# Routed experts computed on token rows sorted by expert instead of densely on every tile

### Which function is being tuned?

```python
router = xf @ Wg
top_logits, idx = jax.lax.top_k(router, 2)
probs = jax.nn.softmax(top_logits.astype(jnp.float32), axis=-1)
w = jnp.zeros((n, 8)).at[jnp.arange(n)[:, None], idx].add(probs)
h = jax.nn.silu(jnp.einsum('tc,ech->eth', xf, W1)) * jnp.einsum('tc,ech->eth', xf, W2)
y = jnp.einsum('eth,ehc,te->tc', h, W3, w)
hs = jax.nn.silu(xf @ Ws1) * (xf @ Ws2)
y = y + hs @ Ws3
...
x = _layernorm(x + y)
```

### What does the change do?

The dense computation of the 11 routed blocks goes. In its place there are three stages.

In the first, `in_turn` runs all layers up to the shared expert, with four tiles at different steps in one round, 11 rounds in all. The router now finds for every token and each of its two experts a place in the region of that expert in a buffer in HBM, `rows_by_expert`, and GpSimd sends the token's row of x3 there, with its weight and its destination in two more columns, by indirect transfers of 128 rows, 8 a tile. The regions are filled beforehand with rows of zero whose destination is out of bounds.

Second, `by_expert` runs over 72 blocks of 128 sorted rows, two at a time (36 duos). SyncE reads the row at which a block begins from a table into a register and loads the block; TensorE turns it, multiplies by the weights of its expert, whose column is read from the same table into a register, turns the hidden units back, and multiplies them by the down weights; VectorE weighs the sums, and GpSimd sends them back to their tokens' rows in a second buffer, `sums_by_token`, by indirect transfers. The steps of a duo are spread over four iterations, and its buffers come from a ring of 4.

Third, the two sums of each token are loaded, added to each other and to x3 with the shared expert's sum, normalized and stored, tile by tile.

The diff, cut to its core (the parts of each engine are marked, and `past[...]` is the count that a semaphore had already reached in an earlier use):

```diff
+    TOKENS = B * T_LEN
+    HALF_H = HID // 2
...
+    ROW = P + 2
+    BLOCKS = 2 * TOKENS // P + EXPERTS
+    DUOS = BLOCKS // 2
+    SENDS = 2 * SUB
...
+    x_sent = nc.dram_tensor("rows_by_expert", [EXPERTS * TOKENS + EXPERTS * P, ROW], F32, kind="Internal").ap()
+    y_sent = nc.dram_tensor("sums_by_token", [2 * TOKENS, P], F32, kind="Internal").ap()
...
+        RING = 4
+        x_block = [sb(f"x_block{n}", [P, 2, ROW]) for n in range(RING)]
...
+        def in_turn(step, counted, weighed):
+            for i in range(NT + 3):
+                def a(*names, t=i):
+                    for name in names:
+                        if 0 <= t < NT:
+                            step(t, name)
+                def b(*names):
+                    a(*names, t=i - 1)
+                def c(*names):
+                    a(*names, t=i - 2)
+                def d(*names):
+                    a(*names, t=i - 3)
+                a("x1 and bias")
+                c("c turned")
+                b("f")
+                a("x1 turned")
+                b("i")
+                a("x1 scaled", "x1 rounded")
+                d("logits")
+                b("z")
+                c("h")
+                b("o")
+                b("iz", "cell")
+                c("y turned")
+                a("q8")
+                d("up 0", "silu 0")
+                d("route 0")
+                a("dequantised")
+                c("lstm stats", "lstm power")
+                d("tanh of the route")
+                b("cell turned")
+                a("ffn stats", "ffn power")
+                d("hid 0", "hi 0")
+                c("lstm shift", "x3")
+                d("route 1", "places")
+                a("ffn shift", "x2")
+                d("up 1", "silu 1")
+                b("cell stats", "cell power")
+                d("lo 0", "down 0")
+                d("place")
+                if i == NT + 2:
+                    counted()
+                c("x3 turned", "x3T")
+                d("send 0", "send 1")
+                d("hid 1", "hi 1")
+                b("cell shift", "c_norm")
+                a("x2 turned", "x2T")
+                d("up 2", "silu 2")
+                d("send 2", "send 3")
+                d("lo 1", "down 1")
+                d("hid 2", "hi 2")
+                d("send 4", "send 5")
+                d("lo 2", "down 2")
+                d("send 6", "send 7")
+                if i == NT + 2:
+                    weighed()
+                d("yT", "yT turned", "with x3")
...
+        def by_expert(load, x_turned, products, h_turned, sums, out):
+            for i in range(DUOS + 4):
+                for step, late in ((load, 0), (x_turned, 0), (products, 1), (h_turned, 2), (sums, 3), (out, 3)):
+                    if 0 <= i - late < DUOS:
+                        step(i - late)
...
@@ SyncE @@
+            sp.wait_ge(s["table_ready"], 1)
+            for p in range(2):
+                sp.wait_ge(rows_sent[p], 16 * SENDS * NT // 2)
+            sp.wait_ge(s["yl_ps"], NT)
+            def load(d):
+                if d >= RING:
+                    sp.wait_ge(sums_sent[d % RING], 32 * (d // RING))
+                for j in range(2):
+                    row = sp.value_load(table_i[0:1, 0, 2 * d + j:2 * d + j + 1], min_val=0, max_val=EXPERTS * TOKENS + (EXPERTS - 1) * P)
+                    sp.dma_start(x_block[d % RING][:, j, :], x_sent[bass.ds(row, P), :]).then_inc(in_r[d % RING], 16)
+            nothing = lambda d: None
+            by_expert(load, nothing, nothing, nothing, nothing, nothing)
...
+            def load_two(t):
+                if t >= 3:
+                    sp.wait_ge(s["two_summed"], past["two_summed"] + t - 2)
+                for half in range(2):
+                    rows = y_sent[half * TOKENS + t * TILE:half * TOKENS + (t + 1) * TILE, :]
+                    sp.dma_start(y_two[t % 3][:, half, :, :], rows.rearrange("(s p) e -> p s e", p=P)).then_inc(in_r[t % 3], 16)
...
@@ ScalarE @@
+            def x_turned(d):
+                act.wait_ge(s["xe_ps"], past["xe_ps"] + d + 1)
+                if d > 1:
+                    act.wait_ge(s["ge_ps"], past["ge_ps"] + d - 1)
+                nc.scalar.activation(xe_hi[d % 2][:], ps_xe[:, 0:2 * P], ACT.Copy).then_inc(s["xehi_ready"], 1)
+            def products(d):
+                act.wait_ge(s["ge_ps"], past["ge_ps"] + d + 1)
+                if d > 1:
+                    act.wait_ge(s["hide_ready"], past["hide_ready"] + d - 1)
+                nc.scalar.activation(silu_e[d % 2][:], pairs_of_banks[d % 2][:, :, 0:HID], ACT.Silu).then_inc(s["silue_ready"], 1)
+            def h_turned(d):
+                act.wait_ge(s["he_ps"], past["he_ps"] + d + 1)
+                if d > 1:
+                    act.wait_ge(s["ye_ps"], past["ye_ps"] + d - 1)
+                nc.scalar.activation(he_hi[d % 2][:], ps_he[d % 2][0:HALF_H, :], ACT.Copy).then_inc(s["hehi_ready"], 1)
...
@@ GpSimd @@
+                elif name.startswith("send"):
+                    k = int(name[-1])
+                    if k == 0:
+                        pool.wait_ge(s["dest_ready"], past["dest_ready"] + t + 1)
+                        pool.wait_ge(s["place_ready"], past["place_ready"] + 2 * t + 2)
+                        pool.wait_ge(s["x3_copied"], past["x3_copied"] + t + 1)
+                        if t == 0:
+                            pool.wait_ge(s["padded"], 16 * (EXPERTS + 1))
+                    half, n = k % 2, k // 2
+                    nc.gpsimd.indirect_dma_start(x_sent[:, :], bass.IndirectOffsetOnAxis(place[p][:, half, n:n + 1], 0),
+                                                 x3_rows[p][:, half, n, :], None).then_inc(rows_sent[p], 16)
...
+            def out_sent(d):
+                pool.wait_ge(s["ye_ready"], past["ye_ready"] + 2 * d + 2)
+                for j in range(2):
+                    nc.gpsimd.indirect_dma_start(y_sent[:, :], bass.IndirectOffsetOnAxis(
+                                                 x_block[d % RING][:].bitcast(I32)[:, j, P + 1:P + 2], 0),
+                                                 y_block[d % RING][:, j, :], None, bounds_check=2 * TOKENS - 1, oob_is_err=False)\
+                      .then_inc(sums_sent[d % RING], 16)
+            by_expert(nothing, nothing, nothing, nothing, nothing, out_sent)
...
@@ VectorE @@
+            def placed(t):
+                both = lambda a: a.unsqueeze(1).to_broadcast([P, 2, SUB, EXPERTS])
+                p = t % 2
+                if t > 1:
+                    dve.wait_ge(rows_sent[p], 16 * SENDS * (t // 2))
+                dve.wait_ge(s["targ_ready"], past["targ_ready"] + t + 1)
+                dve.wait_ge(s["route_step"], ROUTE * (t + 1))
+                nc.vector.scalar_tensor_tensor(picked_w[:], both(tanh_arg[:]), 1.0, picked[:], ALU.add, ALU.mult)\
+                  .then_inc(s["place_step"], 1)
+                dve.wait_ge(s["place_ps"], past["place_ps"] + t + 1)
+                nc.vector.tensor_tensor(picked_at[:], both(ps_io[:, 0:SUB * EXPERTS].rearrange("p (s e) -> p s e", s=SUB)),
+                                        picked[:], ALU.mult).then_inc(s["place_step"], 1)
+                dve.wait_ge(s["place_step"], past["place_step"] + 4 * t + 2)
+                nc.vector.tensor_reduce(place_f[:], picked_at[:], AX.X, ALU.add).then_inc(s["place_step"], 1)
+                nc.vector.tensor_reduce(x3_rows[p][:, :, :, P], picked_w[:], AX.X, ALU.add).then_inc(s["place_ready"], 1)
+                nc.vector.tensor_reduce(tile_sum[:], chosen[:].rearrange("p s e -> p e s"), AX.X, ALU.add)\
+                  .then_inc(s["place_step"], 1)
+                dve.wait_ge(s["place_step"], past["place_step"] + 4 * t + 4)
+                nc.vector.tensor_copy(place[p][:], place_f[:]).then_inc(s["place_ready"], 1)
+                nc.vector.tensor_tensor(seen[:], seen[:], tile_sum[:], ALU.add).then_inc(s["seen_ready"], 1)
...
+            def sums(d):
+                dve.wait_ge(s["ye_ps"], past["ye_ps"] + d + 1)
+                if d >= RING:
+                    dve.wait_ge(sums_sent[d % RING], 32 * (d // RING))
+                for j in range(2):
+                    nc.vector.tensor_scalar(y_block[d % RING][:, j, :], ps_ye[:, P * j:P * j + P], x_block[d % RING][:, j, P:P + 1], 0.5,
+                                            ALU.mult, ALU.mult).then_inc(s["ye_ready"], 1)
...
@@ TensorE, before @@
-                product3(ps_g[j % 3][0:m], *ff(up_cols(j)[0], m), x3T_hi[p][:], x3T_lo[p][:], True, True)\
-                    .then_inc(s["g_ps"], 1)
-                if not early:
-                    pe.wait_ge(s["hid_ready"], n - 1)
-                product3(ps_u[j % 2][0:m], *ff(up_cols(j)[1], m), x3T_hi[p][:], x3T_lo[p][:], True, True)\
-                    .then_inc(s["u_ps"], 1)
...
@@ TensorE @@
+            def expert_at(b):
+                return pe.value_load(table_i[0:1, 1, b:b + 1], min_val=0, max_val=(EXPERTS - 1) * EXW)
+            def x_turned(d):
```

(181 more changed lines are left out.)

1031 lines of the change are left out of this document (428 added, 603 removed).

### What does the profiler show before the change?

How to read it: one execution, slowest core, us unless ns; L and a number is a source line. 1 busy time by engine, 2 the same in 40 slices (tenths; PEclk the granted TensorE clock), 3 DMA queues, 4 the chain that set the end, 5 groups by cost and what they waited for, 6 DMA issues and landing times.

```text
span 548.9 us, 12742 instructions
## 1 busy us (share of the span) xinstructions
PE 491.2 (89%) x4267; PEld 394.2 (72%) x4267; DVE 395.7 (72%) x1102; ACT 323.4 (59%) x711; POOL 306.5 (56%) x416
## 2 busy tenths in 40 slices
PE   4899999999999675789999999999999999999992
PEld 3688888888888453666877777777777777777781
DVE  2276587687686767567877977887887887788673
ACT  3654665675672234357667667657657756756553
POOL 6844364364374122067577576676676667567562
PEclk9699999999999788789999999999999999999998
DMA  5610000000000000000000000000000000000001
GB/s 147 143 37 2 20 22 3 22 21 3 2 4 4 0 1 2 1 1 0 2 1 1 20 1 1 21 1 2 19 2 1 21 0 2 20 1 20 1 0 41
DMA packets 15063, 8.38 MB, mean 15 GB/s; under 512 B 1587, under 2 KB 14998, under 8 KB 14998
## 3 DMA queue, kind: packets, MB, share of 16 engines
q1 hardware_dynamic: 14998, 7.56, 5.2%
HBM read 5.46 MB, written 2.10 MB: 14 GB/s over the span
## 4 chain that ended last, share of the span: by engine, by line
PE 47%; DVE 19%; issue 14%; POOL 9%; ACT 9%; POOLq 1%; DVEq 0%; DMA 0%; SPq 0%; ACTq 0%
PE bank L1467 7%; PE bank0to L1540 5%; POOL hid_lo L959 4%; PE bank L1557 4%; PE bank0to L1471 4%; PE bank L1582 4%; PE bank L1471 4%; PE bank0to L1473 4%; PE bank0to L1472 4%; PE bank L1473 3%; PE bank L1472 3%; ACT x L579 3%; POOL rstd L918 3%; ACT hid_hi L682 2%; DVE cell L1268 2%
## 5 line engine op out<-in xcount | busy, mean ns | idle before, releaser
L959 POOL TENSOR_TENSOR hid_lo<-hid,hid_hi 128x512 fp32r<-128x512 f32 (+1 forms) x111 | 143.7, 1295 | 102.2 <-ACT hid_hi L682 99.2
L1390 DVE TENSOR_TENSOR gu<-bank0to,w_bc 128x512 f32<-128x512 f32 x88 | 60.6, 689 | 35.4 <-PE bank0to L1473 33.6
L1471 PE MATMUL bank0to<-x3T_hi,w_hi 128*128 128x512 f32 (+1 forms) x192 | 79.6, 415 | 1.6 <-DVE x3T_lo L1320 1.6
L1473 PE MATMUL bank0to<-x3T_hi,w_lo 128*128 128x512 f32 (+1 forms) x192 | 76.7, 400 | 0.0
L1472 PE MATMUL bank0to<-x3T_lo,w_hi 128*128 128x512 f32 (+1 forms) x192 | 76.6, 399 | 0.0
L682 ACT ACTIVATE hid_hi<-hid 128x512 fp32r<-128x512 f32 (+1 forms) x112 | 69.9, 624 | 6.4 <-DVE hid L1398 6.0
L1057 DVE TENSOR_TENSOR scores<-bank0to,causal_half 128x768 f32<-128x768 f32 x32 | 30.6, 956 | 41.8 <-PE bank0to L1540 41.5
L1394 DVE TENSOR_TENSOR hid<-gu,bank0to 128x512 f32<-128x512 f32 x64 | 44.0, 687 | 21.2 <-ACT bank0to L671 19.5
L671 ACT ACTIVATE bank0to<-bank0to 128x512 f32<-128x512 f32 x64 | 37.6, 588 | 31.3 <-PE bank0to L1473 31.2
L1471 PE MATMUL bank<-hid_hi,w_hi 128*128 128x512 f32 (+1 forms) x112 | 45.1, 402 | 1.8 <-POOL hid_lo L959 1.8
L1472 PE MATMUL bank<-hid_lo,w_hi 128*128 128x512 f32 (+1 forms) x112 | 44.3, 396 | 0.0
(11 more groups left out here) (229 smaller groups left out, 1177.6 us busy)
## 6 DMA issues: line engine op xcount, KB each, us to landing
x_cur<-in_L_attn_x_dram SPq DMA_DIRECT2D x8, 256.0 KB, 2.9
out_dram<-x SPq DMA_DIRECT2D x8, 256.0 KB, 2.3
w_ff<-in_L_ffn_W_dram SPq DMA_DIRECT2D x2, 704.0 KB, 5.8
w_ff<-in_L_ffn_W_dram SPq DMA_DIRECT2D x8, 88.0 KB, 5.0
w_ff<-in_L_ffn_Ws_dram SPq DMA_DIRECT2D x2, 176.0 KB, 6.3
w_nat<-in_L_attn_W_dram SPq DMA_DIRECT2D x1, 256.0 KB, 3.5
w_raw<-in_L_ffn_weight_int_dram SPq DMA_DIRECT2D x1, 128.0 KB, 3.7
w_ff<-in_L_ffn_Ws_dram SPq DMA_DIRECT2D x1, 128.0 KB, 4.9
```

Of the source, the lines that this page charges most:

```text
L959: nc.gpsimd.tensor_tensor(hid_lo[b][0:m], hid[b][0:m], hid_hi[b][0:m].bitcast(F32), ALU.subtract)\
L1390: nc.vector.tensor_tensor(gu[j % 2][:], ps_u[j % 2][:], w_bc[p][:], ALU.mult)\
L1471: nc.tensor.matmul(o, w1, x_hi, start=first, stop=False)
L1473: return nc.tensor.matmul(o, w0, x_hi, start=False, stop=last)
```

### How long did it take before?

| What | Value |
|---|---|
| time, median of 3 (lowest to highest) | 550.85 us (549.0 to 550.94) |
| the profiled execution: its own time, its span | 550.73 us, 548.9 us |
| TensorE (PE) busy | 491.2 us (89%) |
| VectorE (DVE) busy | 395.7 us (72%) |
| ScalarE (ACT) busy | 323.4 us (59%) |
| GpSimd (POOL) busy | 306.5 us (56%) |
| HBM read, written | 5.46 MB, 2.10 MB |
| chain that ended last, by engine | PE 47%, DVE 19%, issue 14%, POOL 9%, ACT 9% |

### Faster or slower?

New time over old: 1.878, so slower.

The changed kernel takes 1032.85 us (median of 4, 1030.96 to 1038.96) against 550.89 us for the kernel before: 1.878 times as long, with an interval of 1.869 to 1.887. The profiled execution has a span of 1031.2 us.

The account below looks back on a forecast made before the run. The prediction took the expert stage's serial loop as the largest cost: attention and preparation 190, rounds 270, duos 430 and tail 30 us, given as about 910 us, slower than before, with a range of 770 to 1040.

Parts of the forecast that it names:

- attention and preparation: Start of the kernel, up to the end of the attention: forecast to take up to 190 us.
- the rounds of the layers up to the shared expert: New pipeline after the attention: 25 to 28 us a round, 270 us with three rounds of ramp.
- the stage of the routed experts: New stage of 36 duos: forecast at about 430 us, from 12 to 13 us an iteration.
- the tail that gathers the sums: End of the kernel: loads, sums and normalization were forecast to add some 30 us.
- a serial loop in the expert stage: Expert stage: each load waits for the scatter of four duos before, making each iteration one serial loop, 12 to 13 us.
- The size of the loop: One iteration of the expert stage: products, scaling, scatters, landing, register reads and load, forecast at 12 to 13 us.
- scaling: Expert-stage iteration: VectorE's scaling of the sums, forecast at 0.7 us.
- two scatters: Expert-stage iteration: issuing two scatters on GpSimd, estimated at 2.5 us without a profile row.
- landing: Expert-stage iteration: the scatters land in about 2.3 us, as a store of 256 KB does.
- register reads: Expert-stage iteration: register reads before the next load, put at 1 us without a profile row.
- handoffs among the engines and GpSimd's scatters: Rounds: these hold a round at 25 to 28 us, though it needs about 20 us of TensorE.
- What was removed: Dense routed blocks: 11 of 14 leave every tile, 99 products or 23 us each, 182 us of TensorE in all.

### Why was the prediction right?

The prediction was 910 us, slower, with a range of 770 to 1040; measured were 1032.85 us. It was right in direction and in cause. It stayed inside its range by 7 us only, and that is in part luck, because every stage of its sum was put too short: attention and preparation 190 us (198 measured), the rounds of the layers up to the shared expert 270 (306), the stage of the routed experts 430 (482), the tail that gathers the sums 30 (45). Besides, these four terms add up to 920 and not to 910.

**The main cause** of the measured time is a serial loop in the expert stage, which works on duos of two blocks of 128 sorted rows. The load of a duo waits for the scatters (indirect transfers) that send the sums of the duo four before it back, and those were issued at the end of the iteration just before, because the ring has four buffers and the sums come three duos late. The stage takes 482 us, and the steady iteration that was read step by step 13.76 us, of which TensorE works 5.1. With six buffers instead of four and nothing else changed, the kernel took 744.65 us, 288 us less, and a duo 5.0 us in place of 13.2. With four buffers, but the new block turned (transposed on TensorE, the step that needs the load) behind the other steps instead of ahead of them, it took 852.17 us, 181 less. Neither edit changes the work or the bytes, so it is the wait for a buffer and not a limit of throughput. This step of the prediction held as it was put.

**The size of the loop** was 12 to 13 us in the prediction, and the stage 430 us. But the prediction's own terms add up to 12.6 to 14.0 us, which is 454 to 504 us for 36 duos, and the measured 482 lies inside. So the stage came out short by the adding up. The terms, beside what the trace shows: TensorE 4 to 5 us (5.1); scaling 0.7 (1.35, with the handing over to GpSimd); two scatters 2.5 and landing 2.3, 4.8 together (3.5, since the first one flies while GpSimd issues the second); register reads 1 (1.8, with the issue of the loads); load 2.1 to 2.5 (1.94). No trace of the kernel before has a scatter or a register read; these two prices were guesses, and their errors, like the others, nearly cancel.

On the scatter's landing, the Trainium skill, in "DMA: Bandwidth & Descriptors", section "Anatomy of one DMA — SWDGE (gpsimd) path", says that such a transfer has a fixed cost of about 2.0 us, most of it the wait for the write's receipt. The trace is close to this cost, with a median of 2.3 us for up to 64 KB; what part of it is the receipt, no run here shows.

**The rounds**, in which four tiles are at different steps, were put at 25 to 28 us each and 270 us in all, held by handoffs among the engines and GpSimd's scatters. A full round took 34.2 us, and all of them 306, and the mechanism was half right. The place of the scatters in the order does not hold them: issued at the end of a round instead of between the other steps, they left the kernel at 1032.88 us and a full round at 35.0. (That their time on GpSimd holds nothing was not tested.) The order of the handoffs does: moving the end of the last shared block into the next round, the same work in another order, brought the kernel to 996.2 us and a full round to 28.2. But of the 6.0 us that a full round lost there, 3.7 are TensorE's busy time, which fell as its granted clock rose from 0.70 to 0.81. The clock is a part that the prediction left out of the rounds: with 24 products a round that nothing uses, the clock rose to 0.90 and the kernel took 1009.13 us, 23.7 less, with more work.

**What was removed** was counted as 182 us of TensorE's time at full clock. Of this only 56 us came back as time: after the attention there were 362 us in the kernel before, and the rounds take 306. The new tail (45) and a longer attention stage (11) use them up, so that without the expert stage the changed kernel's stages sum to 198 + 306 + 45 = 549 us, the span of the whole kernel before (548.9). In the kernel before, TensorE was busy for 244 of 258 us at full clock; in a round of the changed kernel it is busy for 21.7 of 34 us, at a granted clock of 0.70. A reading of this, which no run tests by itself, is that the dense blocks had filled the time in which the recurrence and the router wait on each other's engines.

**The tail** was put at 30 us and took 45: two loads of 256 KB, two additions, a normalization and a store for each of 8 tiles, with TensorE idle.

**The attention stage** was 11 us longer in this trace, which was not foreseen. Its last product starts at 197.8 us in place of 187.1 (the second of the two starts in each row; these are the kernel before, the changed kernel, and the changed kernel with six buffers):

```profile
L1601 PE MATMUL bank<-wT,attnT x64: 275/377/581, 31.8 to 187.1; 128*128 128x128 f32 x64
```

```profile
L1612 PE MATMUL bank<-wT,attnT x64: 275/377/579, 31.1 to 197.8; 128*128 128x128 f32 x64
```

```profile
L1612 PE MATMUL bank<-wT,attnT x64: 275/377/579, 30.5 to 190.0; 128*128 128x128 f32 x64
```

In the traces of five variants of the changed kernel, which leave this stage as it is, it starts between 190.0 and 193.8 us. So 3 to 7 us are seen in each of them, and the rest of the 11 belongs to the one execution. Filling the buffer of sorted rows moves 2080 KB eight times in that window, where the DMA engines' busy share is 0.69 for the 0.12 of before. That this causes the delay was not tested.

### What carries over to other kernels?

When a ring of buffers runs through transfers, count by how many iterations the last step on a buffer comes after its load (the lag), and take this from the number of buffers. What is left over has to cover the way from that step to the next load's arrival: the store, its landing, the register reads and the load. Here four buffers with a lag of three left only the step from one iteration to the next, so each iteration paid the whole way; two more buffers, or the dependent step last in the iteration, took away 288 or 181 us.

Work that is removed from a busy engine comes back as time only as far as nothing else sets the pace: here 56 us of 182. Ask of every dense product what waits it may have been filling, and cost the sparse version without it, at a clock measured where the engine waits as much. And add up the terms once more: here the terms of the loop were better than their sum.

### What did the runs show of the hardware that was not expected?

An indirect scatter of 128 rows of 512 bytes holds GpSimd for 0.98 us, and the next one starts 0.30 us later; it lands 2.3 us after its issue (median). A load whose address comes from a register cost SyncE about 0.4 us (0.26 and 0.15) for the read of the register ahead of 0.33 us for the issue.

TensorE's granted clock fell to 0.50, the lower of its two levels (1.2 and 2.4 GHz), in a window of the expert stage where it was busy for 18.54 of 24.6 us, with the new block turned last. With six buffers it was 0.67, between the two, though TensorE was busy for 18.67 of 20 us; in the dense kernel before it was 1.00 with 244.05 of 258 us. What made the difference is not shown. Two products of 128 columns, from the chains of the kernel with the block turned last and of the changed kernel (start us, us, what):

```profile
713.20 0.21 PE bank L1845
```

```profile
714.10 0.11 PE bank L1843
```

In the first kernel the granted clock is 0.50 from 712.9 to 715.3, and they follow each other by 0.21 us. In the changed kernel's iteration it is 0.50 from 710.1 to 713.5 and 1.00 from 713.6 to 715.2, and there they follow each other by 0.11 us. So what lowers the clock costs TensorE time in its own work too.
